# Attention output handled once per four query tiles, V projected for eight heads, relative products stored by partition

**Profiler page.** One profiled execution on the slowest core, in us unless ns is written; L12 is line 12 of the kernel. 1 busy time (PEld: TensorE's weight loads), 2 busy tenths in 40 slices (PEclk: granted clock), 3 DMA queues, 4 the chain that ended last, 5 costly groups with the idle time before them and its releaser, 6 DMA issues. The chain is left out here.

```text
span 1463.0 us, 33960 instructions
## 1 busy us (share of the span) xinstructions
PE 1258.1 (86%) x8515; PEld 875.5 (60%) x8516; DVE 1093.3 (75%) x3360; ACT 857.3 (59%) x1851; POOL 495.0 (34%) x610
## 2 busy tenths in 40 slices
PE   4599699696996997969979958799999999999995
PEld 2377577575775875757757744444555555555553
DVE  4488688686885886868858854678888777777774
ACT  2788688686886886867868843443222333333332
POOL 2223233233232332332323301077841443344343
PEclk9699899898998998999989989999999999999998
DMA  5567587677685876775857784433672333333332
GB/s 163 166 203 253 176 261 227 199 237 225 193 262 161 254 234 195 235 247 169 271 176 237 233 261 168 143 112 125 212 185 62 57 54 54 57 56 55 54 57 29
DMA packets 211404, 245.65 MB, mean 168 GB/s; under 512 B 25177, under 2 KB 171361, under 8 KB 211265
## 3 DMA queue, kind: packets, MB, share of 16 engines
q1 hardware_dynamic: 193280, 210.18, 46.9%
q0 software_dynamic: 17984, 33.67, 10.6%
HBM read 128.62 MB, written 115.18 MB: 167 GB/s over the span
## 5 line engine op out<-in xcount | busy, mean ns | idle before, releaser
L1456 PE MATMUL ph<-W,xT 128*128 (+1 forms) x824 | 389.6, 596 | 0.0
L493 DVE COPY PT<-pT 128x384 f32<-128x384 f32 (+3 forms) x512 | 249.8, 488 | 99.9 <-PE pT L651 95.4
L371 ACT ACTIVATE S<-S,low 128x128 f32<-128x128 f32 (+3 forms) x515 | 288.5, 561 | 46.6 <-DVE low L486 34.8
L651 PE MATMUL pT<-ident,S 128*128 128x128 f32 x1280 | 242.6, 288 | 83.7 <-issue 68.0
L366 ACT ACTIVATE E<-pE 128x128 f32<-128x128 f32 (+3 forms) x532 | 227.8, 430 | 103.5 <-PE pE L639 100.4
L486 DVE CUSTOM_DVE_ANT_0 S<-pK,R 128x128 f32<-128x128 f32 (+3 forms) x516 | 247.3, 479 | 7.3 <-PE pK L644 5.6
L311 POOL TENSOR_SCALAR_AFFINE_SELECT R<-R 128x512 f32<-128x512 f32 x130 | 82.6, 635 | 457.0 <-DMA R<-rel 456.3
L651 PEld LDWEIGHTS pT<-ident,S 128*128 128x128 f32 x1280 | 149.5, 145 | 117.6 <-issue 65.8
L639 PE MATMUL pE<-er,qz 128*128 128x128 f32 (+3 forms) x532 | 181.4, 345 | 38.0 <-ACT E L366 30.9
L644 PE MATMUL pK<-kz,qz 128*128 128x128 f32 (+3 forms) x516 | 207.4, 403 | 0.3 <-DVE low L486 0.3
L1456 PEld LDWEIGHTS ph<-W,xT 128*128 128x128 f32 x824 | 141.5, 192 | 100.3 <-issue 100.3
(11 more groups left out here) (165 smaller groups left out, 1976.5 us busy)
## 6 DMA issues: line engine op xcount, KB each, us to landing
rel<-E SPq DMA_DIRECT2D x33, 1024.0 KB, 5.2
R<-rel SPq DMA_DIRECT2D x33, 1024.0 KB, 7.0
rel<-E SPq DMA_DIRECT2D x33, 768.0 KB, 4.1
R<-rel SPq DMA_DIRECT2D x33, 768.0 KB, 7.0
rel<-E SPq DMA_DIRECT2D x33, 512.0 KB, 4.5
R<-rel SPq DMA_DIRECT2D x33, 512.0 KB, 5.2
scratch<-in_L_ffn_w_dram SPq DMA_DIRECT2D x40, 256.0 KB, 3.7
xrow<-slot_rows SPq DMA_DIRECT2D x71, 128.0 KB, 2.0
```

Of the source, the lines that this page charges most:

```text
L371: nc.scalar.activation(s, s, ACT.Exp, bias=low[i][:, h:h + 1], scale=-1.0).then_inc(expd, 1)
L493: nc.vector.tensor_copy(PT[n % 2][:, h, 0:i + 1, :], place(n, h)[:, 0:i + 1, :]).then_inc(t_out, 1)
L651: last = nc.tensor.transpose(place(n, h)[:, j, :], S[i][:, h, j * P:(j + 1) * P], ident[:])
L1456: return nc.tensor.matmul(ph[k][:], xT[k][:, c, :], W13[:, e, c, at:at + F2], start=(c == 0), stop=(c == KD - 1))
```

**Old kernel.**

- time, median of 3 runs: 1466.69 us (1466.45 to 1470.71)
- profiled execution: time, span: 1464.7 us, 1463.0 us
- busy over the span: PE, PEld, DVE, ACT, POOL: 86%, 60%, 75%, 59%, 34%
- busy in 300 to 400 us: PE, PEld, DVE, ACT, POOL: 84.59, 69.85, 77.09, 79.14, 31.52 us
- share of the DMA engines busy in 300 to 400 us: 0.69
- granted TensorE clock in 300 to 400 us: 0.95
- DVE reciprocal of 128x4, mean: 174 ns
- R coming back from DRAM, 1024 KB, issue to landing: 7.0 us

**Task.**

```python
def attention(query, key, value, Wq, bq, Wk, bk, Wv, bv, Er):   # B=8, S=512, D=256, H=16, dh=16
    q, k, v = heads(query @ Wq.T + bq), heads(key @ Wk.T + bk), heads(value @ Wv.T + bv)
    QEr = einsum('bhsd,ld->bhsl', q, Er)
    Srel = _skew(QEr)                      # row s shifted left by S-1-s
    attn = (einsum('bhsd,bhtd->bhst', q, k) + Srel) / sqrt(dh)
    attn = softmax(where(causal, attn, -inf), axis=-1)
    return einsum('bhst,bhtd->bhsd', attn, v).transpose(0, 2, 1, 3).reshape(B, S, D)

x = x + tanh(g_xattn) * attention(_layernorm(x), ctx, ctx, ...)
x = x + tanh(g_ffn) * ffn(_layernorm(x), ...)   # 8 experts, top 2, and one shared
```

**Patch.** V is projected for eight heads at once, in every second stage, with matmuls 128 columns wide in place of 64. The sums of a stage's four units go side by side into the bank pO, which is copied, transposed (four blocks into one bank), inverted, divided and added to X once, in unit 0 of the next stage, and not in every unit. The turns of pT are numbered anew, VectorE waits for the sums of the unit before at the end of every unit, and TensorE writes three blocks of pO before the loop. The relative products lie in DRAM with all four heads of a query behind each other, so that a row of a transfer is four times as long.

```diff
--- before.py
+++ after.py
@@ -110,15 +110,15 @@
 
 
         kz = [[sb(f"kz{i}_{j}", [P, SEQ], F32R) for j in range(2)] for i in range(2)]
-        V = [sb(f"V{i}", [P, TB, HS, VW]) for i in range(2)]
+        V = [sb(f"V{i}", [P, TB, 2 * HS, VW]) for i in range(2)]
         E = [sb(f"E{i}", [P, HS, WIDTH[i]]) for i in range(TB)]
         R = [sb(f"R{i}", [P, HS, WIDTH[i]]) for i in range(TB)]
         S = [sb(f"S{i}", [P, HS, WIDTH[i]]) for i in range(TB)]
         low = [sb(f"low{i}", [P, HS]) for i in range(TB)]
         PT = [sb(f"PT{i}", [P, HS, TB, P]) for i in range(2)]
-        oT = sb("oT", [P, P])
-        rsum = sb("rsum", [P, HS])
-        att = sb("att", [P, HS, DH])
+        oT = sb("oT", [P, TB, P])
+        rsum = sb("rsum", [P, TB * HS])
+        att = sb("att", [P, TB, HS, DH])
 
         pE = [pb(f"pE{i}", [P, SEQ]) for i in range(2)]
         pK = [pb(f"pK{i}", [P, SEQ]) for i in range(2)]
@@ -126,7 +126,7 @@
         pO = pb("pO", [P, SEQ])
         pM = pb("pM", [P, SEQ])
 
-        rel = [[nc.dram_tensor(f"rel{c}_{i}", [HS, P, WIDTH[i]], F32) for i in range(TB)]
+        rel = [[nc.dram_tensor(f"rel{c}_{i}", [P, HS * WIDTH[i]], F32) for i in range(TB)]
                for c in range(2)]
 
         ident_in = sem("ident_in")
@@ -174,10 +174,12 @@
         B_DMAS = 2 * 2 * HS + 1
 
         PRE = 3 + 1 + 9
-        PER = 16
+        PER = 14
 
         def tasks(c, i):
 
+            if i == 3 and c % 2 == 0:
+                return []
             if i:
                 return [{1: "k", 2: "q", 3: "v"}[i]]
             return {1: ["xnT0", "xnT1"], 3: ["ctxT0", "ctxT1"]}.get(c, [])
@@ -187,26 +189,31 @@
         def parts(c, i, h):
             if i:
                 blocks = {"k": ([0, 1], [2, 3], [], []), "v": ([], [0, 1], [2, 3], []), "q": ([0], [1], [2], [3])}
-                w = tasks(c, i)[0]
-                return [(w, blocks[w][h])] if blocks[w][h] else []
+                return [(w, blocks[w][h]) for w in tasks(c, i) if blocks[w][h]]
             return [(w, range(TB)) for w in tasks(c, i) if int(w[-1]) == h - 1]
 
 
 
 
         QUERY = 2
-        TURN = {h: h + (h > QUERY) for h in range(HS)}
-        TURN["o"] = QUERY + 1
-        TURNS = HS + 1
-        assert UNITS % 2 == 0
+        COPIED = 4
+        TURNS = UNITS * HS + STAGES
+        assert TURNS % 2 == 0 and UNITS % 2 == 0
 
         def turned(b, n, h):
 
-            return TURNS * (UNITS * b + n + 1) + TURN[h]
+            before = HS * n + (n + TB - 1) // TB
+            if h == "o":
+                return TURNS * b + before + QUERY + 1
+            return TURNS * b + before + h + (n % TB == 0 and h > QUERY)
 
         def place(n, h):
 
             return pT[turned(0, n, h) % 2]
+
+        def finished(b, c):
+
+            return STAGES * b + c + 2
 
         def ended(b, n):
 
@@ -254,16 +261,16 @@
             def store(b, n):
                 c, i = n // TB % STAGES, n % TB
                 sp.wait_ge(e_out, (UNITS * b + n) * HS + HS)
-                sp.dma_start(rel[c % 2][i][:].rearrange("h p w -> p h w"), E[i][:]).then_inc(e_dram[n % 2], 16)
+                sp.dma_start(rel[c % 2][i][:], E[i][:].rearrange("p h w -> p (h w)")).then_inc(e_dram[n % 2], 16)
 
             def load(b, n):
                 c, i = n // TB % STAGES, n % TB
-                w, d = WIDTH[i], rel[c % 2][i][:]
+                w, d = HS * WIDTH[i], rel[c % 2][i][:]
                 sp.wait_ge(*in_dram(b, n))
                 if not (isinstance(b, int) and n < TB):
                     sp.wait_ge(scored, HS * (UNITS * b + n - TB + 1))
-                src = bass.AP(tensor=d.tensor, offset=d.offset + P - 1, ap=[[w - 1, P], [P * w, HS], [1, w]])
-                sp.dma_start(R[i][:], src).then_inc(r_in[i], 16)
+                src = bass.AP(tensor=d.tensor, offset=d.offset + P - 1, ap=[[w - 1, P], [1, w]])
+                sp.dma_start(R[i][:].rearrange("p h w -> p (h w)"), src).then_inc(r_in[i], 16)
 
             for u in range(LEAD):
                 store(0, u)
@@ -463,11 +470,11 @@
             def evict(w, c, n):
                 dve.wait_ge(misc, n)
                 if w == "v":
-                    out = V[c % 2][:, :, :, 0:DH]
-                    bias = bv[:, HS * DH * c:HS * DH * (c + 1)].rearrange("p (t h d) -> p t h d", t=1, h=HS)
+                    out = V[c // 2][:, :, :, 0:DH]
+                    bias = bv[:, HS * DH * c:HS * DH * (c + 2)].rearrange("p (t h d) -> p t h d", t=1, h=2 * HS)
                     nc.vector.tensor_tensor(
-                        out, pM[:, 0:TB * HS * DH].rearrange("p (t h d) -> p t h d", t=TB, h=HS),
-                        bias.broadcast_to([P, TB, HS, DH]), ALU.add).then_inc(misc_out, 1)
+                        out, pM[:].rearrange("p (t h d) -> p t h d", t=TB, h=2 * HS),
+                        bias.broadcast_to([P, TB, 2 * HS, DH]), ALU.add).then_inc(misc_out, 1)
                 else:
                     nc.vector.tensor_copy((xnT if w[:3] == "xnT" else ctxT)[:, int(w[-1]), :], pM[:]).then_inc(misc_out, 1)
 
@@ -494,40 +501,39 @@
 
             def copy_o(b, n):
                 dve.wait_ge(av, ended(b, n))
-                nc.vector.tensor_copy(oT[:], pO[:, 0:P]).then_inc(o_out, 1)
+                nc.vector.tensor_copy(oT[:], pO[:].rearrange("p (t q) -> p t q", t=TB)).then_inc(o_out, 1)
 
 
 
             def by_query(n, turn):
-                return place(n, turn)[:, 0, :].rearrange("p (h d) -> p h d", h=HS)
-
-            def invert(b, n, turn="o"):
-                dve.wait_ge(t_mm, turned(b, n, turn) + 1)
-                nc.vector.reciprocal(rsum[:], by_query(n, turn)[:, :, DH]).then_inc(inv_done, 1)
-
-            def divide(b, n, turn="o"):
-                dve.wait_ge(inv_done, ended(b, n - 1))
-                dve.wait_ge(x_done, ended(b, n - 1))
-                nc.vector.tensor_tensor(att[:], by_query(n, turn)[:, :, 0:DH],
-                                        rsum[:].rearrange("p (h a) -> p h a", a=1).broadcast_to([P, HS, DH]),
+                return place(n, turn).rearrange("p t (h d) -> p (t h) d", h=HS)
+
+            def invert(b, c, turn="o"):
+                dve.wait_ge(t_mm, turned(b, TB * c, turn) + 1)
+                nc.vector.reciprocal(rsum[:], by_query(TB * c, turn)[:, :, DH]).then_inc(inv_done, 1)
+
+            def divide(b, c, turn="o"):
+                dve.wait_ge(inv_done, finished(b, c - 1))
+                dve.wait_ge(x_done, finished(b, c - 1))
+                nc.vector.tensor_tensor(att[:].rearrange("p t h d -> p (t h) d"), by_query(TB * c, turn)[:, :, 0:DH],
+                                        rsum[:].rearrange("p (n a) -> p n a", a=1).broadcast_to([P, TB * HS, DH]),
                                         ALU.mult).then_inc(t_out, 1)
 
-            def add(b, n, turn="o"):
-                c, i = (n - 1) % UNITS // TB, (n - 1) % TB
-                dve.wait_ge(t_out, turned(b, n, turn) + 3)
-                x = X[:, TB * b + i if n else (TB * b + TILES - 1) % TILES, HS * DH * c:HS * DH * (c + 1)]
-                nc.vector.scalar_tensor_tensor(x, att[:].rearrange("p h d -> p (h d)"), tanh_g[:, 0:1], x,
+            def add(b, c, turn="o"):
+                dve.wait_ge(t_out, turned(b, TB * c, turn) + COPIED)
+                first, p = (TB * b if c else (TB * b + TILES - TB) % TILES), (c - 1) % STAGES
+                x = X[:, bass.ds(first, TB), HS * DH * p:HS * DH * (p + 1)]
+                nc.vector.scalar_tensor_tensor(x, att[:].rearrange("p t h d -> p t (h d)"), tanh_g[:, 0:1], x,
                                                ALU.mult, ALU.add).then_inc(x_done, 1)
 
             for v in V:
                 nc.vector.memset(v[:], 1.0).then_inc(ones_in, 1)
             dve.wait_ge(ones_in, 2)
 
-            nc.vector.memset(V[(STAGES - 1) % 2][:, :, :, 0:DH], 0.0).then_inc(t_out, 1)
+            nc.vector.memset(V[1][:, :, :, 0:DH], 0.0).then_inc(t_out, 1)
             for pt in PT:
                 nc.vector.memset(pt[:], 1.0).then_inc(t_out, 1)
             nc.vector.memset(att[:], 0.0).then_inc(x_done, 1)
-            dve.sem_inc(t_out, TURNS + 2 - 3)
             dve.sem_inc(o_out, 1)
             dve.wait_ge(x_first, 16)
             first, some, rest = range(TB), range(TB, TILES // 2), range(TILES // 2, TILES)
@@ -569,32 +575,33 @@
                     c, i = n // TB, n % TB
                     u = UNITS * b + n
                     for h in range(HS):
-                        if h == 1:
+                        if h == 1 and i == 0:
                             copy_o(b, n - 1)
                         copy_t(b, n, h)
-                        if h == QUERY:
-                            invert(b, n)
-                        if h == QUERY + 1:
-                            add(b, n)
+                        if h == QUERY and i == 0:
+                            invert(b, c)
+                        if h == QUERY + 1 and i == 0:
+                            add(b, c)
                         if h == 0:
```

(45 more changed lines are left out.)

**Predicted.** The prediction took TensorE to set the attention loop's pace: VectorE freed of 3.4 us per stage, TensorE of 0.9 plus part of 1.4 idle, taken as 1.8; 32 stages give 58 us, so 1409 us, range 1376 to 1440.

**Effect.** The edit saved 2.7% of the run time.

| | before | after |
|---|---|---|
| time, median | 1466.89 us (1466.45 to 1470.71) | 1428.41 us (1426.82 to 1430.93) |
| ratio, with 95% interval | | 0.9727 (0.9713 to 0.9742) |
| span of the profiled execution | 1463.0 us | 1425.2 us |
| attention loop, first to last copy of PT | 776.1 us | 737.5 us |
| the rest of the span behind it | 617.1 us | 617.8 us |

The account below looks back on a forecast made before the run.

Parts of the forecast that it names:

- I expect this stall to stay: Attention loop: TensorE's unexplained stall, some 9.7 us in each iteration of about 98 us, remains after the change.
- TensorE then sets the pace, and I take 1.8 us per stage: Attention loop: with VectorE freed of more work, TensorE sets the pace; 1.8 us less per stage, 58 us over 32 stages.
- The terms of work: Per attention stage: merged copy 692 ns, division 425, addition 480, VectorE 2.2 us less work; V products save TensorE 0.9 us.
- the prediction's case for a slower kernel: Merged output work, 1.8 us in one narrow tile instead of 1.0, holds up scores: 0.8 us per stage, 1493 us; chance 0.05.
- Transfers with longer rows take nothing off the path: Attention loop: GpSimd waits for the relative products but VectorE's score does not, so longer transfer rows save nothing.
- The feed-forward half stays as it is: The part from the feed-forward half to the end keeps its time; no change.

**Why the prediction was right in its number and wrong in its reason.**

**The main cause.** The kernel became faster because TensorE waits less for its own code behind the branch that closes the attention loop, and not because of the work it spared. A unit is one tile of 128 queries of one stage; an iteration has sixteen, 0 to 15, and unit 15 is the one that crosses the branch. It fell from 14.8 to 9.0 us. The other fifteen took 83.3 us of an iteration before and 83.5 after.

The place of the loop in the code is enough for such a gain. With nothing but 47 empty instructions put ahead of that loop, the kernel before took 1432.5 us (ratio 0.976), where the whole change took 1428.4 (ratio 0.973); the two intervals, 0.9736 to 0.9786 and 0.9713 to 0.9742, overlap. The attention loop took 776.1 us before, 736.4 with the 47 instructions, 737.5 with the change. The change moves the loop by the same 47 instructions, because it adds twelve matmuls ahead of it, and it makes the loop shorter too, 1752 instructions for 1854. Both count: with the loop of 1752 moved on by 47 more, or made 32 longer in its place, the changed kernel took 1446 us each time, and its ratio rose from 0.973 to 0.985 and 0.982. So between a third and a half of its gain hangs on the loop being that short in that place.

**How it works here.** At the branch back to the head of the loop TensorE waited twice for code before, 5.8 us and, right behind the first weight load, 3.5 us, and the idle clock came on top: the granted clock was 0.50 from 260 to 267 us, the 1.2 GHz level, after TensorE had stood since 256. Moved by 47 instructions, the same loop waits once, 4.2 us. The times agree with the loop's head lying shortly ahead of the end of a block of code before the move, so that a second block was needed at once, and behind the beginning of one after it; no trace gives the addresses, so this is argued and not shown. In the changed kernel there are no fetches from the third iteration on and no wait of TensorE for code; VectorE then starts 3.3 us late, which TensorE's wait had hidden before, so that little more is gained by it.

The Trainium skill, "Runtime: NRT & Kernel Launch", section "Instruction fetch mechanics", says that engines read their code in blocks of 16 KiB, 256 instructions, ahead in sequence, and that a taken branch whose target lies outside the current window of two blocks forces a fetch before execution goes on. The trace agrees on the block and on the wait: each packet of that queue has 16,384 bytes, the first of an iteration leaves 1.7 to 3.6 us behind the branch instruction (once just ahead of it), and TensorE's next instruction runs 1.3 to 2.3 us after the last block fetched there has landed. It differs on the window: in the changed kernel the branch goes back over 1752 instructions, and six times out of seven no block is fetched and the branch takes 0.2 us (6.2 to 6.7 us in the kernel before); the measurement decides.

**"I expect this stall to stay."** This is the step that failed. The prediction read the 9.7 us per iteration as a stall that nothing explained and left it out of the sum, though it was a tenth of each iteration. It was a wait for code, of which the page of the kernel before has 81 packets of 16 KB in an instruction queue, ten to an iteration in the trace. In the changed kernel it is gone behind six of seven branches (VectorE's 3.3 us remain there), and that was the whole gain.

**"TensorE then sets the pace, and I take 1.8 us per stage."** This step failed too: by it the work spared on both engines was to shorten each of 32 stages by 1.8 us, 58 us in all. It brought nothing: the fifteen units that don't cross the branch took 83.3 us of an iteration before and 83.5 us after. The terms of work were sized well (the merged copy, division and addition at 690, 417 and 486 ns, against forecasts of 692, 425 and 480; the V products fell by about 1 us per stage, against 0.9), and VectorE's waits for the sums of the output did go (39.1 to 6.4 us in 600). But in sum none of it shortened the path:

- In the second and third tile of a stage ScalarE hardly pauses, with the exponents, the copies of the relative products and two kinds of copies of K. TensorE waits for its copies (35.7 us in 600 after, 21.1 before), and VectorE, spared work, waits for TensorE (110.5 us, against 77.7 before, of which most was the stall). Giving VectorE one of ScalarE's copies of K in the changed kernel, 746 ns there in place of 687, took 16 us off, and the three units behind such a copy fell from 7.1 to 5.9 us. Of the 18.2 us by which its loop was shorter, only 3 lie in the units that cross the branch, so fetches don't explain it.
- The merged instructions all stand in the narrowest unit. There the path seems to go through VectorE: units 4, 8 and 12, the narrowest of their stages, took 0.8 to 0.9 us more, and the same with the output merged alone. That is about what the prediction's case for a slower kernel had priced, 0.8 us per stage. It was paid back elsewhere in the stage, by the V products missing from every second last tile (5.7 to 4.7 us in unit 11) and by units 5, 9 and 13 (5.2, 4.8 and 5.2 us to 4.6), while units 6, 10 and 14 behind them rose from 6.7 to 7.1.
- V for eight heads alone was worth nothing (ratio 0.9997, 0.9982 to 1.0012). The output of four tiles handled together, alone, gave 0.9869, less than the 47 instructions alone give, although it moves the loop by the same 47: with both fetching their code in every iteration, its loop took 758.2 us against 736.4. About 12 of these 22 us are the price of merging: they lie in the units that don't cross the branch, which took 84.7 us per iteration against 82.9. The other 10 lie at the branch, where the wait for code was 5.9 us against 4.2, two blocks being fetched at once in place of one.

**"Transfers with longer rows take nothing off the path."** Right: alone they gave 1.0014 (1.0004 to 1.0025), though the packets of the run fell from 211404 to 109259.

**"The feed-forward half stays as it is."** Right: 617.1 us before and 617.8 after, from VectorE's last copy of the transposed weights (PT) to the end.

That the number lay in the range was luck: the 38.5 us that came from the shorter wait for code, which the prediction had said would stay, happened to be near the 58 us that it expected of the work.

**What stays open.** The changed kernel holds its code only in its place: 32 instructions more in the loop brought the fetches back, and so did 47 ahead of it. Over all branches of the traces TensorE's next instruction of any kind came 3.6 to 4.5 us behind its last matmul where one block was fetched at the branch and 5.1 to 6.0 where two were; why a given kernel fetches one or two stays open, and so does which lengths and places let a loop stay. That VectorE's late start is a wait for its own code was only argued, from the time of the fetches.

**What to carry to other kernels.**

When a profile shows the first instruction of a long loop's iteration late by "issue", look at the instruction queues, and before any other change to the kernel put some dozens of empty instructions ahead of the loop: if the time moves by per cents (here 47 of them took 2.4% off the kernel before and put 1.2% on the changed one), all comparisons of versions of that kernel mix the place of the code with their own merit. Work spared on an engine counts only where that engine ends the wait, so read the tiles one by one: here ScalarE ended it in the wide ones, and merging put VectorE's work into the one narrow tile where VectorE did.

**What the runs showed of the hardware that was not expected.**

- A branch back to a loop whose code was fetched again cost TensorE one wait of 3.9 to 6.1 us, or two with together 9.1 to 11.2 us, depending on the place of the loop: 1854 instructions waited 9.7 us, and the same 1854 shifted by 47 waited 4.2 us.
- A fetch of 16 KB that left alone at the branch took 0.9 to 1.2 us; of two that left within 0.5 us of each other the slower mostly took 2.0 to 2.7 us.
- A loop of 1752 instructions was fetched no more after its second iteration in one place, and fetched in every iteration 47 instructions further on.
- VectorE's next instruction came 2.8 to 6.0 us behind its own branch in every kernel, 3.8 to 3.9 us in the changed one from the second iteration on.
- The clock followed these waits. For before and for the kernel with 47 instructions ahead, the windows over the branch (window; PE, PEld, DVE, ACT, POOL busy us; granted clock, DMA share, GB/s) are these, before first:

```profile
260.00:265.00 5.00, 0.00 (x0) 0.18 (x1) 0.00 (x0) 0.00 (x0) 1.33 (x3) 0.50 0.73 254
265.00:267.00 2.00, 1.71 (x22) 1.31 (x25) 0.72 (x3) 0.74 (x2) 0.00 (x0) 0.50 0.04 12
```

```profile
257.00:259.50 2.50, 0.00 (x0) 0.00 (x0) 0.00 (x0) 1.00 (x2) 0.86 (x2) 1.00 1.00 260
259.50:262.00 2.50, 2.23 (x33) 1.89 (x35) 0.72 (x3) 0.89 (x2) 0.98 (x2) 0.62 1.01 356
```

The clock is low after the short wait too (0.62 in the 2.5 us behind it, 0.81 in the next 4), but before it was low already while TensorE waited.
